# Two experts per token on rows sorted by expert, in place of nine experts on every token

**Profiler page.** How to read it: one execution, slowest core, us unless ns; L and a number is a source line. 1 busy time by engine, 2 the same in 40 slices (tenths; PEclk the granted TensorE clock), 3 DMA queues, 4 the chain that set the end, 5 groups by cost and what they waited for, 6 DMA issues and landing times. The chain is left out here.

```text
span 2955.8 us, 69065 instructions
## 1 busy us (share of the span) xinstructions
PE 2440.0 (83%) x21712; PEld 1834.4 (62%) x21968; DVE 2101.5 (71%) x4069; ACT 1566.3 (53%) x1669; POOL 534.0 (18%) x873
## 2 busy tenths in 40 slices
PE   5557888888888888888888888876799579999999
PEld 3334666666666666666666666655577437777777
DVE  5565888888888888888888888888666744444444
ACT  3246666666666666666666666642566432222222
POOL 3352221222222112212212222101200210000000
PEclk8778999999999999999999999997899889999999
DMA  6969999999999999999999999960000200000000
GB/s 186 168 177 344 355 356 353 359 362 359 357 355 355 355 358 355 352 354 350 352 363 358 355 356 355 357 227 0 7 1 0 72 2 8 8 7 7 7 7 15
DMA packets 215789, 670.46 MB, mean 227 GB/s; under 512 B 31419, under 2 KB 70063, under 8 KB 215487
## 3 DMA queue, kind: packets, MB, share of 16 engines
q1 hardware_dynamic: 188991, 611.09, 56.9%
q0 software_dynamic: 26752, 58.77, 8.4%
HBM read 341.53 MB, written 328.20 MB: 227 GB/s over the span
## 5 line engine op out<-in xcount | busy, mean ns | idle before, releaser
L608 ACT ACTIVATE ub<-pu 128x1152 f32<-128x1152 f32 x512 | 579.2, 1131 | 504.2 <-DMA ring<-ub 453.5
L632 DVE CUSTOM_DVE_ANT_0 sc<-pa,bd 128x1024 f32<-128x1024 f32 x512 | 626.7, 1224 | 284.1 <-PE pa L525 253.9
L623 DVE COPY pt<-pp 128x512 f32<-128x512 f32 x1024 | 658.8, 683 | 27.3 <-PE pp L536 22.9
L595 ACT ACTIVATE sc<-sc,mn 128x1024 f32<-128x1024 f32 x512 | 586.3, 1145 | 124.7 <-DVE mn L632 120.6
L536 PE MATMUL pp<-ident_sb,sc 128*128 128x128 f32 x4096 | 578.3, 286 | 18.3 <-issue 17.8
L536 PEld LDWEIGHTS pp<-ident_sb,sc 128*128 128x128 f32 x4096 | 453.8, 144 | 127.9 <-issue 126.5
L516 PE MATMUL pu<-rp,qv 128*128 (+2 forms) x1920 | 360.1, 307 | 136.1 <-ACT ub L608 114.6
L552 PE MATMUL po<-pt,vh 128*32 128x128 f32 x8192 | 336.7, 283 | 153.2 <-DVE on L651 118.1
L516 PEld LDWEIGHTS pu<-rp,qv 128*128 (+1 forms) x1920 | 176.9, 101 | 234.5 <-issue 164.7
L552 PEld LDWEIGHTS po<-pt,vh 128*32 128x32 f32 x8192 | 197.5, 110 | 184.1 <-issue 122.4
L525 PE MATMUL pa<-kk,qu 128*128 (+1 forms) x768 | 255.7, 388 | 17.7 <-issue 4.8
(11 more groups left out here) (185 smaller groups left out, 3372.2 us busy)
## 6 DMA issues: line engine op xcount, KB each, us to landing
ring<-ub SPq DMA_DIRECT2D x512, 576.0 KB, 5.2
bd<-ring SPq DMA_DIRECT2D x512, 512.0 KB, 6.2
qsplit<-parts SPq DMA_DIRECT2D x48, 384.0 KB, 5.0
qv<-qsplit POOLq DMA_DIRECT2D x256, 64.0 KB, 5.4
kk<-qsplit POOLq DMA_DIRECT2D x256, 64.0 KB, 5.8
qu<-qsplit POOLq DMA_DIRECT2D x256, 64.0 KB, 6.5
rp<-rsplit POOLq DMA_DIRECT2D x8, 1024.0 KB, 14.7
x_sb<-in_x SPq DMA_DIRECT2D x4, 1024.0 KB, 12.9
```

Source lines behind the costliest of these rows:

```text
L595: nc.scalar.activation(sc[:, it % 4, :], sc[:, it % 4, :], ACT.Exp, scale=-1.0, bias=mn[:, it % 4:it % 4 + 1]).then_inc(s_exp, 1)
L608: nc.scalar.activation(ub[:, it % 2, :].rearrange("p (c n) -> p c n", c=3), pu[:, :, 0:UB], ACT.Copy).then_inc(s_ub, 1)
L623: nc.vector.tensor_copy(pt[:, it % 2, c * 512:(c + 1) * 512], pp[:, c, :]).then_inc(s_pt, 1)
L632: nc.vector.tensor_tensor_reduce(out=sc[:, it % 4, :], in0=pa[:, :], in1=bd[:, it % 4, :], scale=1.0, scalar=3e38, op0=ALU.add, op1=ALU.mi ...
```

**Starting point.**

| what | value |
| --- | --- |
| median of 3 runs | 2970.45 us (2965.04 to 2970.76) |
| profiled execution: own time, span | 2957.52 us, 2955.8 us |
| mean granted TensorE clock | 0.944 of full speed |
| TensorE (PE) busy | 2440.0 us, 83% |
| VectorE (DVE) busy | 2101.5 us, 71% |
| ScalarE (ACT) busy | 1566.3 us, 53% |
| GpSimd (POOL) busy | 534.0 us, 18% |
| the page's 40 slices, PE in tenths | 5557888888888888888888888888876799579999999 |
| of these, DVE in tenths | 5565888888888888888888888888888666744444444 |
| chain that ended last | PE 18% of the span; its lines L1629 (down) 6%, L1610 (gate, up) 10%, L1617 (spread) 1% |

**Task.**

```python
TOP_K, D, E, F = 2, 256, 8, 192
x = hidden_states.reshape(-1, d)                      # 4096 x 256
scores = sigmoid(x @ W_gate_router)                   # 4096 x 8
_, sel = jax.lax.top_k(scores + expert_bias, TOP_K)
top_scores = jnp.take_along_axis(scores, sel, axis=1)
top_scores = top_scores / (top_scores.sum(-1, keepdims=True) + EPS)
shared = silu(x @ Wg_s) * (x @ Wu_s) @ Wd_s           # every token
tok = jnp.repeat(jnp.arange(T), TOP_K)
h = silu(einsum('nd,edf->enf', x[tok], Wg)) * einsum('nd,edf->enf', x[tok], Wu)
out_all = einsum('enf,efd->end', h, Wd)
routed = out_all[sel.reshape(-1), jnp.arange(2 * T)] * top_scores.reshape(-1)[:, None]
out = shared.at[tok].add(routed)                      # x + out is the result
```

**Patch.** Only the expert stage and one part of cross-attention differ. While cross-attention runs, 16 transfers fill a DRAM buffer `xsort` of 78 x 128 rows with zeros. In the expert stage all tokens are normalised and kept, and the logits and the two choices are computed as before. Matmuls with a triangle and with ones give every (token, choice) its rank among the rows of its expert, separately for the two halves of the tokens; VectorE turns ranks into row numbers. Each half has 39 tiles of 128 rows, and a tile belongs to one expert. GpSimd scatters the normalised rows into `xsort` by indirect DMA (one per 128 tokens and choice, 64 in all), and later gathers the results from `ysort` in the same way.

The work goes by units of 128 rows: 20 shared tiles, 78 sorted tiles, 12 shared tiles. A unit turns x (two transposes), multiplies by gate and up at once (6 matmuls of 384 columns), turns the hidden values (two transposes) and multiplies by down (6 matmuls of 256 columns). In slot s, TensorE turns x of unit s, does gate and up of unit s-1, turns the hidden values of unit s-2, and does down of unit s-3. A sorted unit's expert is read into a register of TensorE, and its weights are addressed by it. SyncE's queue fetches sorted tiles into a ring of four and stores the results.

```diff
+        zeros_set = sem("y_zeros_set")
+        zeros = sb("zeros", [P, SORTED_ROWS * D // P // 16], fp32)
+                for s in t.early:
+                    sp.sem_clear(s)
+                sp.wait_ge(zeros_set, 1)
+                part = SORTED_ROWS // 16
+                for n in range(16):
+                    sp.dma_start(d["xsort"][n * part:(n + 1) * part, :].rearrange("r e -> (r e)").rearrange("(p w) -> p w", p=P),
+                                 zeros[:, :]).then_inc(t.s_zeroed, 16)
+                sp.wait_ge(t.s_zeroed, t.zeroed)
...
+        XS = 4
+        LAG_DOWN = 3
+        FIRST = 20
+        units = [("shared", NT - 1 - i) for i in range(FIRST)]
+        units += [("routed", l) for l in range(2 * HL)]
+        units += [("shared", NT - 1 - i) for i in range(FIRST, NT)]
...
             @block.sync
+                def fetch(l):
+                    sp.wait_ge(dispatched[l // HL], 16 * 2 * HT)
+                    if l >= XS:
+                        sp.wait_ge(x_turned, FIRST + l - XS + 1)
+                    sp.dma_start(sorted_x[:, l % XS, :], d["xsort"][l * P:(l + 1) * P, :]).then_inc(sorted_loaded[l % XS], 16)
+
+                def store_y(l):
+                    sp.wait_ge(y_copied, l + 1)
+                    sp.dma_start(d["ysort"][l * P:(l + 1) * P, :], y_sb[:, l % YS, :]).then_inc(y_stored[l % YS], 16)
+
+                for l in range(XS):
+                    fetch(l)
+                for l in range(2 * HL):
+                    store_y(l)
+                    if l + XS < 2 * HL:
+                        fetch(l + XS)
+                sp.wait_ge(shared_added, NT)
+                for n, tile in enumerate(combined_order):
+                    sp.wait_ge(tile_combined, n + 1)
+                    b, i = tile // TPB, tile % TPB
+                    sp.dma_start(d["out"][b, i * P:(i + 1) * P, :], t.x[:, tile, :]).then_inc(out_stored, 16)
...
+                pool.wait_ge(tile_normalised, NT)
+                pool.wait_ge(t.s_zeroed, t.zeroed)
+                pool.wait_ge(rows_ready, 2)
+                for half in range(2):
+                    for i in range(HT):
+                        for c in range(2):
+                            tile = half * HT + i
+                            pool.indirect_dma_start(d["xsort"][:, :], bass.IndirectOffsetOnAxis(ap=row_id[c][:, tile:tile + 1], axis=0),
+                                                    xhat[:, tile, :], None).then_inc(dispatched[half], 16)
+                for n, tile in enumerate(combined_order):
+                    if n % HT == 0:
+                        done = (n // HT + 1) * HL
+                        for slot in range(YS):
+                            pool.wait_ge(y_stored[slot], 16 * len([l for l in range(done) if l % YS == slot]))
+                    if n >= GS:
+                        pool.wait_ge(tile_combined, n - GS + 1)
+                    for c in range(2):
+                        pool.indirect_dma_start(picked[:, n % GS, c, :], None, d["ysort"][0:done * P, :],
+                                                bass.IndirectOffsetOnAxis(ap=row_id[c][:, tile:tile + 1], axis=0)
+                                                ).then_inc(picked_loaded[n % GS], 16)
+
...
+                def turn_x(s):
+                    kind, i = units[s]
+                    if kind == "routed":
+                        pe.wait_ge(sorted_loaded[i % XS], 16 * (i // XS + 1))
+                        src = sorted_x[:, i % XS, :]
+                    else:
+                        src = xhat[:, i, :]
+                    if s >= 2:
+                        pe.wait_ge(x_low_ready, s - 1)
+                    for c in range(KC):
+                        last = nc.tensor.transpose(x_ps[:, s % 2, c * P:(c + 1) * P], src[:, c * P:(c + 1) * P], t.ident[:, :])
+                    last.then_inc(x_turned, 1)
+
+                def gate_up(s):
+                    kind, i = units[s]
+                    if kind == "routed":
+                        if i == 0:
+                            pe.wait_ge(owners_ready, 1)
+                            pe.wait_ge(low_part_ready, 2 * NE)
+                        expert[s] = pe.value_load(owner_id[0:1, i:i + 1], min_val=0, max_val=E - 1)
+                    elif s == 0:
+                        pe.wait_ge(low_part_ready, 2)
+                    pe.wait_ge(x_low_ready, s + 1)
+                    gate_up_free(pe, s)
+                    n = 0
+                    for c in range(KC):
+                        for a, b in terms:
+                            w = wgu[b][:, c, E, :] if kind == "shared" else \
+                                wgu[b][:, c, bass.ds(expert[s], 1), :].rearrange("p a n -> p (a n)")
+                            last = nc.tensor.matmul(gu_ps[:, s % 2, 0:2 * F], x_parts[a][:, s % 2, c, :], w,
+                                                    start=n == 0, stop=n == KC * 3 - 1)
+                            n += 1
+                    last.then_inc(gate_up_ready, 1)
+
...
+                def down(s):
+                    kind, i = units[s]
+                    pe.wait_ge(hidden_low_ready, s + 1)
+                    down_free(pe, s)
+                    if s == RANKS - LAG_DOWN + 1:
+                        pe.wait_ge(ranks_kept, 1)
+                    n = 0
+                    for c in range(2):
+                        for a, b in terms:
+                            w = wd[b][:, c, E, :] if kind == "shared" else \
+                                wd[b][:, c, bass.ds(expert[s], 1), :].rearrange("p a n -> p (a n)")
+                            last = nc.tensor.matmul(y_ps[:, s % 2, 0:D], h_parts[a][:, s % 2, c, :], w,
+                                                    start=n == 0, stop=n == 5)
+                            n += 1
+                    last.then_inc(down_ready, 1)
...
+                for s in range(NU + LAG_DOWN):
+                    if s < NU:
+                        turn_x(s)
+                    if 1 <= s <= NU:
+                        gate_up(s - 1)
+                    if 2 <= s <= NU + 1:
+                        turn_hidden(s - 2)
+                    if s >= LAG_DOWN:
+                        down(s - LAG_DOWN)
+                    if s == RANKS:
...
+                def keep_y(s):
+                    kind, l = units[s]
+                    if kind == "routed":
+                        act.wait_ge(down_ready, s + 1)
+                        if l >= YS:
+                            act.wait_ge(y_stored[l % YS], 16 * (l // YS))
+                        nc.scalar.activation(y_sb[:, l % YS, :], y_ps[:, s % 2, 0:D], ACT.Copy).then_inc(y_copied, 1)
+
...
+                for s in range(NU + LAG_DOWN):
+                    if s < NU:
+                        rest_x(s)
+                    if 1 <= s <= NU:
+                        product(s - 1)
+                    if 2 <= s <= NU + 1:
+                        rest_hidden(s - 2)
+                    if s >= LAG_DOWN:
+                        add_shared(s - LAG_DOWN)
+                    route_beside(s)
+                    for n in combine_at.get(s, ()):
+                        combine(n)
+                for n in range(HT, NT):
+                    combine(n)
 
...
```

More of the change, by code:

```diff
@@ L31 @@
 QU, QV, KK = range(3)
+HALF_TILES = NT // 2
+HALF_UNITS = 2 * HALF_TILES + E - 1
+SORTED_ROWS = 2 * HALF_UNITS * P
+ROUTE_W = HALF_TILES + E * NT + 4 * E + HALF_UNITS
 def slots(eng, groups, size, tail, slot):
@@ L93, in sem @@
         def sem(name):
-            return t.ctx.enter_context(nc.semaphore(name))
+            t.early.append(t.early_ctx.enter_context(nc.semaphore(name)))
+            return t.early[-1]
         PAIR = 2
@@ L1047, in _ @@
                 nc.gpsimd.memset(values_sb[:, :, :], 0.0).then_inc(values_placed, 1)
+                nc.gpsimd.memset(zeros[:, :], 0.0).then_inc(zeros_set, 1)
                 pool.wait_ge(loaded, 48)
@@ L1249, in build_experts @@
     fp32r = mybir.dt.float32r
+    int32 = mybir.dt.int32
     NE = E + 1
[L1251 to L1254, removed]
+    FC = F // 2
+    HT = NT // 2
+    HL = HT * 2 + E - 1
+    HROWS = HL * P
+    NP = NT // 2
     outer = ExitStack()
@@ L1258, in sem, with sb @@
             return t.ctx.enter_context(nc.semaphore(name))
-        def keep(name, shape, dt):
+        def sb(name, shape, dt):
             return outer.enter_context(nc.sbuf_tensor(name, shape, dt))
[L1263 to L1375, removed]
-                    for n in range(len(pieces)):
-                        r, hi, lo = piece(n)
-                        loaded(pool, n)
-                        if n >= BY_ACT:
-                            nc.gpsimd.tensor_copy(hi, r).then_inc(high_part_ready, 1)
-                        pool.wait_ge(high_part_ready, n + 1)
-                        nc.gpsimd.tensor_tensor(lo, r, hi.bitcast(fp32), ALU.subtract).then_inc(low_part_ready, 1)
-                @block.tensor
-                def _(pe):
-                    pe.wait_ge(router_loaded, 32)
```

(268 more changed lines are left out.)

464 lines of the change are left out of this document (302 added, 162 removed).

**Outcome.** The kernel now needs 5.9% more time.

The changed kernel takes 3141.61 us (median of 4 runs, 3140.67 to 3144.14) where the kernel before takes 2970.59: 1.0588 of it, with a 95% interval of 1.0573 to 1.0602. It is slower by 171 us, although TensorE has far less to do. The profiled execution has a span of 3139.0 us and a mean granted clock of 0.857.

The account below looks back on a forecast made before the run. TensorE bounded the old expert loop; now each sorted slot would wait for its fetch. Stage start 2333 + 120 before + 570 for 78 slots + 45 behind = 3068, plus 15 gives 3083; predicted 3085 us, 2960 to 3220 for 8 in 10.

Parts of the forecast that it names:

- the ring of four tiles: Sorted slots: the fetch of tile l+4 waits behind the store of tile l, so TensorE stands still 3.4 us per slot.
- TensorE's needed work: Expert stage: matmuls 1.8 us and transposes 0.47 make 2.3 us a unit, 250 us for 110 units, against 536 before.
- A slot: Sorted stretch: 7.3 us for each sorted slot, 570 us for 78, more than the old loop.
- The wait: Each sorted slot: TensorE idle for copy (0.38 us), two DMA issues (0.38 each) and landing (2.3), 3.4 us.
- The landing: Fetch of a sorted tile in each sorted slot: 2.3 us for the data to land.
- The slot's own work: TensorE's work in a sorted slot: 2.3 us, made 3.4 by a clock of 0.67, plus 0.5 for register read and addressing.
- The guessed 0.5 us: Each sorted slot: register read and addressing by expert, put at 0.5 us without a row.
- The ends: Expert stage: about 120 us of preparation, routing and scatters before the sorted slots; 45 us of gathers, last sums and stores behind.
- the prediction's 1 us: Ahead of the sorted slots: an estimated 1 us for each of 32 scatters.
- allowance of 15 us from span to median: End of the sum: 15 us added to go from the profiled span, 3068 us, to the median, 3083.
- Zeroing the buffer: Cross-attention: writing the zeros hides under it; no time was added.
- The strongest case for faster: Sorted slots: clock stays at 1.00, fetches land 0.5 us sooner, slot 5.2 us, time 2919 us; chance of faster 0.13.

**Why the prediction was right, and where its terms were off.**

- **The main cause is the place of a fetch in an in-order queue.** The prediction said that the ring of four tiles does not run ahead: SyncE issues the fetch of tile l+4 behind the store of tile l, and that store waits for the last thing TensorE does before it needs tile l+4. So it was: 74 waits of 3.04 us in the changed kernel, none of them left when the fetch was issued ahead of the store. With that order alone the kernel took 2735.37 us instead of 3141.61. The 406 us are those of the 78 sorted slots, 581.4 us with the fetch behind the store and 175.3 with it ahead.
- **What the 406 us are made of.** 225 us are the waits themselves. Then the clock: extra matmuls in the waits, with the waits left in place, raised the granted clock from 0.61 of 2.4 GHz (a mix of its two levels, 1.2 and 2.4 GHz) to 1.00, and a slot without its wait and its extra matmuls fell from 4.57 to 2.95 us, 127 us over 78 slots. (That kernel took only 104 us less: extra matmuls and what was left of the waits were 15 us longer than the waits had been, and in that run the stage began 7 us later.) The last 55 us are the 0.7 us by which a slot at the full clock, 2.95 us behind a wait, is longer than the 2.25 us of one that does not wait. All of it lies between the start of a tile's turning and the first matmul of the gate and up that follows.
- **The 0.7 us are most likely the register read.** Between the two, TensorE reads into a register which expert's weights this gate and up needs. After a wait, gate and up began 0.85 us after the turning did in the changed kernel. At the one wait behind which the gate and up of a shared unit came, which reads no register, they began after 0.34 us (2486.68 to 2487.02), although the clock was at half there. With the fetch ahead and no waits, gate and up began 0.13 to 0.36 us after the turning, register read and all. No run takes the read out, so this is argued from these rows and not shown.
- **The change's saving was real, and the queue took it back.** TensorE's needed work fell as forecast: 2.25 us for a sorted unit when nothing is waited for (forecast 2.3). With the fetch ahead the kernel is 234 us faster than the kernel before (2968.89 beside it), with the fetch behind 171 us slower.
- **A slot was put at 7.3 us and took 7.45** (581.4 / 78), from terms that were off both ways, so that it came so near is partly luck. The wait was put at 3.4 us for copy, two issues and landing, and was 3.04. The landing took 2.1 us instead of 2.3; and as landing is counted from the start of the fetch's issue, the sum counted that issue, 0.38 us, twice. The slot's own work was put at 3.9 us (2.3 at a clock of 0.67, which makes 3.4, and 0.5 for the register read, for which no row of before stood) and was 4.57 (581.4 less 224.8 of waits, over 78). The guessed 0.5 us came out (0.85 less 0.34); the clock was put too high. The first sorted slot, which has no register read and whose matmuls of 384 columns were at half clock, took 4.08 us (2486.68 to 2490.76).
- **The ends were put too short, by 47 us.** From the stage's start to the first sorted tile it took 141 us, not 120. The first scatter starts after 96 us, where the prediction had 87 for all preparation: TensorE runs the router's logits, for which the routing waits, busy 20.00 of 20 us at a clock of 0.50. The scatters follow each other in 1.27 us; the prediction's 1 us had no row behind it. From the last sorted tile to the end it took 71 us, not 45: VectorE has the last sums queued behind all units, so gathers stop after four tiles for 13 us, and the other 24 then take 1.26 us each. These 47 us and the 11 us of the slots lead from the prediction's sum of 3083 us to 3142. Its allowance of 15 us from span to median held by luck: the median lies 2.6 us above the span, but the stage began 12 us later than in the profile before.
- **Zeroing the buffer is hidden**, as forecast: GpSimd's idle time from the bias sums to the end of cross-attention is 230.67 us with it and 230.64 without.
- **The strongest case for faster** had the clock at 1.00 and landings 0.5 us quicker, a slot of 5.2 us (it also left out the register read). Landings were 0.2 us quicker than priced, but the clock did not hold: it was 0.61 with TensorE idle 3 us in each slot.

On the clock the Trainium skill, page "TensorE: Matmul & The Clock Gate", section "HAM oscillation — how this bites in real kernels", describes a loop in which every tile waits for a DMA and so starts throttled. The trace agrees: the first matmuls behind a wait run at half clock (0.32 us apart, where 0.18 is the full clock), and the granted clock was 0.61 with the waits, 1.00 without them and with extra work in them. The page "Perfetto Trace Analysis" of the Trainium skill, section "DMA Optimizations", says that in loops it may make sense to give loads one issuing engine and stores another; no run here did that, and reordering one queue was enough.

**What to carry to other kernels.**

A ring of buffers prefetches only as far as the queue that fills it lets it: for each load, list what stands ahead of it in its queue and which engine's work that waits for. If that work comes last before the load is needed, the ring of that size gives no head start. Two remedies were measured here: the load ahead of the store (2735.37 us instead of 3141.61), and one place more in the ring (2809.68 us). A short wait in every iteration can cost more than its own length: here 225 us of waits cost 406, since TensorE also lost clock, and each slot took 0.7 us more even at the full clock.

**What the runs showed of the hardware that was not expected.**

- A slot behind a wait takes longer at the full clock too: 2.95 us for a unit of which 2.25 us was enough when units followed on. The 0.7 us stand at the place where TensorE reads a register.
- TensorE counted as busy all the time is not TensorE at the full clock. While the changed kernel ran the router's logits, as transposes and matmuls of 8 columns, TensorE was busy 20.00 of 20 us at a granted clock of 0.50; no run varied this (by stretch, changed kernel):

```profile
2380.00:2400.00 20.00, 20.00 (x99) 20.00 (x99) 0.00 (x0) 12.97 (x26) 11.30 (x11) 0.50 0.14 42
```

- An indirect DMA of 128 rows of 1 KB occupies GpSimd for 0.97 us and the next one starts 1.27 us after it. The 32 scatters of the first half so take 41 us; the shared units ahead hide the first 17 us of them, and TensorE then stood idle for 28.0 us until the first sorted tile had landed (timeline of GpSimd, changed kernel):

```profile
2445.11 0.96 POOL L1480 DMA_INDIRECT xsort<-zxhat,row_id_first  x1 [0.30 <-issue]
2446.38 0.96 POOL L1480 DMA_INDIRECT xsort<-zxhat,row_id_second  x1 [0.30 <-issue]
```
